# Graph layer in fp32: four message units multiplied as rounded parts, and the last tail's steps placed anew

### Which function is being tuned?

```python
# x [4096,128], adj [4096,4096], W [128,128], all fp32
h = relu(layernorm(x))
x = x + adj @ (exp(-evals * t)[:, None] * (adj.T @ h))        # spectrum, then diffusion
h = relu(layernorm(x))
msg = h @ W + B
sens = exp(-(1/adj - 1)**2 / 0.5)
x = x + where(adj < 1, sens, 0) @ msg                          # messages
```

### What was edited?

Of the message units of chunks 3 to 6, the units 262, 263 and 264 (chunk 3 whole, chunk 4 first half) and 269 (chunk 6 second half) are multiplied in parts: the weights get a hi and a lo part as diffusion units have, the messages of chunks 3, 4 and 6 get parts in node_hi and node_lo, and each unit becomes 12 matmuls of 256 columns in fp32r. Three ScalarE copies and three VectorE subtractions of 128x512 are added for the messages' parts, four of 128x1024 each for the units' parts. The tail of the last chunk, which had most steps at unit 263, has them at 265, with the relu at 268 and the bias at 270.

```diff
--- before.py
+++ after.py
@@ -89,6 +89,8 @@
 OWN_EARLY = [(f, at) for f in (1, 2, 3) for at in (14, 18, 22, 26)]
 
 MESSAGES_IN = {5: 0, 6: 1, 7: 2}
+SPLIT_PARTS = ((3, 0), (3, 1), (4, 0), (6, 1))
+MESSAGES_SPLIT = sorted({m for m, _ in SPLIT_PARTS})
 UNITS = stream()
 AT = {unit: u for u, unit in enumerate(UNITS)}
 SEG_END = [AT[SPECTRUM, f, TILE_ORDER[f][-1], (bank + count) // PIECES - 1] for f, (bank, count) in enumerate(SEGMENTS)]
@@ -116,7 +118,7 @@
 
 def is_whole(u):
     kind = UNITS[u][0]
-    return kind == MESSAGE or kind == SPECTRUM and UNITS[u][2] in WHOLE_TILES[UNITS[u][1]] or \
+    return kind == MESSAGE and UNITS[u][1:] not in SPLIT_PARTS or kind == SPECTRUM and UNITS[u][2] in WHOLE_TILES[UNITS[u][1]] or \
         kind == DIFFUSE and UNITS[u][2] in WHOLE_GROUPS
 
 
@@ -167,20 +169,27 @@
     return steps | ({"hi": u + 10, "lo": u + 10} if f == len(SEGMENTS) - 1 else {"hi": u + 12, "lo": u + 13})
 
 
+LAST_LAGS = {"copy": 4, "turn": 1, "add": 4, "stats": 4, "aggr": 4, "ln": 4, "exp": 4, "nr1": 4, "nr2": 4,
+             "rstd": 4, "shift": 4, "centre": 4, "turn_h2": 6, "relu": 7, "msg": 7, "bias": 9}
+
+
 def tail_at(m):
 
 
     u = CHUNK_END[m]
     if m == LAST:
-        steps = {step: u + 2 for step in ("copy", "add", *LN_LAGS, "centre", "relu", "bias")}
-        return steps | {"turn": u + 1, "turn_h2": u + 6, "msg": u + 7}
+        return {step: u + lag for step, lag in LAST_LAGS.items()} | {"hi": None, "lo": None}
     if m in (0, LAST - 1):
         steps = {"copy": u + 5, "turn": u + 2, "add": u + 6, "stats": u + 7, "aggr": u + 7, "ln": u + 11, "exp": u + 11,
                  "nr1": u + 11, "nr2": u + 11, "rstd": u + 12, "shift": u + 12, "centre": u + 16,
-                 "turn_h2": u + 13, "relu": u + 18, "msg": u + 16, "bias": u + 19}
+                 "turn_h2": u + 13, "relu": u + 18, "msg": u + 16, "bias": u + 19, "hi": None, "lo": None}
+        if m in MESSAGES_SPLIT:
+            steps |= {"hi": u + 21, "lo": u + 22}
         return steps
     steps = {"copy": u + 5, "turn": u + 3, "add": u + 8, "centre": u + 24, "turn_h2": u + 22, "relu": u + 28,
-             "msg": u + 26, "bias": u + 31}
+             "msg": u + 26, "bias": u + 31, "hi": None, "lo": None}
+    if m in MESSAGES_SPLIT:
+        steps |= {"hi": u + 35, "lo": u + 36}
     return {step: u + 9 + lag for step, lag in LN_LAGS.items()} | steps
 
 
@@ -336,6 +345,8 @@
     h2t_ready = sem("h2t_ready")
     msg_summed = sem("msg_summed")
     msg_ready = sem("msg_ready")
+    msg_hi_ready = sem("msg_hi_ready")
+    msg_parted = sem("msg_parted")
     mag_done = sem("mag_done")
     ln_done = sem("ln_done")
     inv_done = sem("inv_done")
@@ -633,6 +644,11 @@
                     act.wait_ge(h2_turned, m + 1)
                     nc.scalar.activation(rows[:, m % 2], ps[:, H2_BANK, :].rearrange("p (b c) -> p b c", b=BLOCK),
                                          ACT.Relu).then_inc(h2t_ready, 1)
+                for m in here(TAIL_AT, "hi", u):
+
+                    act.wait_ge(msg_ready, m + 1)
+                    nc.scalar.activation(block_of(node_hi, MESSAGES_SPLIT.index(m)), messages_of(m), ACT.Copy)\
+                        .then_inc(msg_hi_ready, 1)
                 for j in here(WEIGHT_AT, "ln", u):
 
                     act.wait_ge(mag_done, j + 1)
@@ -756,6 +772,11 @@
                                             ps[:, MSG_BANK, :].rearrange("p (b c) -> p b c", b=BLOCK),
                                             b_sb[:, :].unsqueeze(1).broadcast_to([P, BLOCK, C]),
                                             ALU.add).then_inc(msg_ready, 1)
+                for m in here(TAIL_AT, "lo", u):
+                    nth = MESSAGES_SPLIT.index(m)
+                    dve.wait_ge(msg_hi_ready, nth + 1)
+                    nc.vector.tensor_tensor(block_of(node_lo, nth), messages_of(m), block_of(node_hi, nth).bitcast(F32),
+                                            ALU.subtract).then_inc(msg_parted, 1)
                 for j in here(WEIGHT_AT, "mag", u):
 
                     wait_own(dve, j)
@@ -833,13 +854,31 @@
                 if kind == MESSAGE:
                     pe.wait_ge(msg_ready, a + 1)
                 if kind == MESSAGE:
+                    tiles = [(k, (k - PIECES * b) * BANK) for k in range(PIECES * b, PIECES * (b + 1))]
+
+                    def multiply(half, k, still, moving, part, parts):
+                        return nc.tensor.matmul(ps[:, MESSAGE_BANKS[half], :BANK // HALVES], still, half_of(moving, half),
+                                                start=(a, k, part) == (0, 0, 0),
+                                                stop=(a, k, part) == (LAST, BLOCK - 1, parts - 1))
+                    if not is_whole(u):
+                        first = BLOCK * MESSAGES_SPLIT.index(a)
+                        pe.wait_ge(msg_parted, MESSAGES_SPLIT.index(a) + 1)
+                        wait_hi(pe, u)
+                        for half in range(HALVES):
+                            for k, at in tiles:
+                                moving = hi_of(u)[:, at:at + BANK]
+                                multiply(half, k, node_hi[:, first + k, :], moving, 0, 3)
+                                multiply(half, k, node_lo[:, first + k, :], moving, 1, 3)
+                        wait_lo(pe, u)
+                        for half in range(HALVES):
+                            for k, at in tiles:
+                                last = multiply(half, k, node_hi[:, first + k, :], lo_of(u)[:, at:at + BANK], 2, 3)
+                        last.then_inc(unit_used, 1)
+                        return
                     wait_source(pe, u)
                     for half in range(HALVES):
-                        for k in range(PIECES * b, PIECES * (b + 1)):
-                            moving = source(u)[:, (k - PIECES * b) * BANK:(k - PIECES * b + 1) * BANK]
-                            last = nc.tensor.matmul(ps[:, MESSAGE_BANKS[half], :BANK // HALVES], messages_of(a)[:, k, :],
-                                                    half_of(moving, half), start=(a, k) == (0, 0),
-                                                    stop=(a, k) == (LAST, BLOCK - 1))
+                        for k, at in tiles:
+                            last = multiply(half, k, messages_of(a)[:, k, :], source(u)[:, at:at + BANK], 0, 1)
                         if u == END - 1:
                             last.then_inc(out_summed, 1)
                     if u < END - 1:
```

### What did one profiled run look like?

How to read it: one execution, slowest core, us unless ns; L and a number is a source line. 1 busy time by engine, 2 the same in 40 slices (tenths; PEclk the granted TensorE clock), 3 DMA queues, 4 the chain that set the end, 5 groups by cost and what they waited for, 6 DMA issues and landing times.

```text
span 443.5 us, 7467 instructions; the slowest of 8 cores (439.0 to 443.5 us)
## 1 busy us (share of the span) xinstructions
PE 427.4 (96%) x1898; PEld 331.8 (75%) x1898; DVE 361.2 (81%) x511; ACT 355.3 (80%) x448; POOL 0.8 (0%) x8
## 2 busy tenths in 40 slices
PE   1999999999999999999999999999999999999997
PEld 1545547778888878888887787878878787887886
DVE  1545646898899998999979999999999879798421
ACT  3555747789999989999998899998999989699220
POOL 0000000000000000000000000000000000000000
PEclk9999999999999999999999999999999999999999
DMA  7999999999999999999898969999999999993000
GB/s 207 324 309 345 316 337 331 337 322 335 327 313 337 328 321 316 303 330 343 292 300 280 302 244 304 320 342 323 340 321 330 346 338 313 336 328 154 1 1 24
DMA packets 36184, 128.82 MB, mean 290 GB/s; under 512 B 4272, under 2 KB 4784, under 8 KB 36144
## 3 DMA queue, kind: packets, MB, share of 16 engines
q1 hardware_dynamic: 36144, 128.35, 88.0%
HBM read 128.07 MB, written 0.26 MB: 289 GB/s over the span
## 4 chain that ended last, share of the span: by engine, by line
PE 83%; DMA 10%; DVE 3%; ACT 2%; issue 1%; DVEq 0%; SPq 0%; ACTq 0%
PE ps L868 21%; PE ps L862 20%; PE ps L863 20%; DMA raw<-adj_nat 9%; PE ps L855 8%; PE ps L840 6%; PE ps L883 3%; PE ps L800 2%; PE ps L912 2%; DMA x<-x_in 1%; ACT own L573 1%; ACT hi L653 1%; DVE lo_slot L786 1%; DVE own L774 0%; DVE node_hi L786 0%
## 5 line engine op out<-in xcount | busy, mean ns | idle before, releaser
L653 ACT ACTIVATE hi<-raw 128x1024 fp32r<-128x1024 f32 x212 | 217.4, 1051 | 38.5 <-DMA raw<-adj_nat 19.9
L862 PE MATMUL ps<-hi,s_hi 128*128 128x512 f32 x240 | 99.0, 413 | 0.0
L863 PE MATMUL ps<-hi,s_lo 128*128 128x512 f32 x240 | 93.7, 391 | 0.0
L786 DVE TENSOR_TENSOR lo_slot<-raw,hi 128x1024 fp32r<-128x1024 f32 x72 | 87.8, 1219 | 5.7 <-ACT hi L653 4.5
L862 PE MATMUL ps<-hi,node_hi 128*128 128x512 f32 x214 | 88.0, 411 | 0.6 <-ACT hi L653 0.6
L863 PE MATMUL ps<-hi,node_lo 128*128 128x512 f32 x214 | 83.5, 390 | 0.0
L863 PEld LDWEIGHTS ps<-hi,s_lo 128*128 128x128 f32 x240 | 45.2, 188 | 10.2 <-issue 1.7
L862 PEld LDWEIGHTS ps<-hi,s_hi 128*128 128x128 f32 x240 | 45.1, 188 | 10.2 <-issue 1.7
L862 PEld LDWEIGHTS ps<-hi,node_hi 128*128 128x128 f32 x214 | 40.2, 188 | 13.5 <-issue 6.0
L786 DVE TENSOR_TENSOR node_lo<-raw,hi 128x1024 fp32r<-128x1024 f32 x35 | 42.7, 1219 | 9.1 <-PE ps L868 7.7
L786 DVE TENSOR_TENSOR s_hi<-raw,hi 128x1024 fp32r<-128x1024 f32 x34 | 41.5, 1221 | 9.0 <-ACT hi L653 8.4
(11 more groups left out here) (78 smaller groups left out, 534.2 us busy)
## 6 DMA issues: line engine op xcount, KB each, us to landing
raw<-adj_nat SPq DMA_DIRECT2D x128, 512.0 KB, 10.5
raw<-adj_t SPq DMA_DIRECT2D x112, 512.0 KB, 7.8
x<-x_in SPq DMA_DIRECT2D x3, 512.0 KB, 14.1
x<-x_in SPq DMA_DIRECT2D x2, 256.0 KB, 5.9
out<-x SPq DMA_DIRECT2D x2, 128.0 KB, 1.7
w_sb<-w_in SPq DMA_DIRECT2D x1, 64.0 KB, 6.8
b_sb<-b_in SPq DMA_DIRECT2D x1, 64.0 KB, 9.2
ev_sb<-evals SPq DMA_DIRECT2D x1, 16.0 KB, 11.1
```

Of the source, the lines that this page charges most:

```text
L653: nc.scalar.activation(hi_of(u), source(u), ACT.Copy).then_inc(hi_done, 1)
L786: nc.vector.tensor_tensor(lo_of(u), source(u), hi_of(u).bitcast(F32), ALU.subtract).then_inc(lo_done, 1)
L862: nc.tensor.matmul(ps[:, bank, :], still_hi[:, tile, :], moving, start=first, stop=False)
L863: nc.tensor.matmul(ps[:, bank, :], still_lo[:, tile, :], moving, start=False, stop=False)
```

### How long did it take before?

| | value |
|---|---|
| time, median of 3 runs | 446.31 us (446.22 to 446.44) |
| the profiled execution's own time | 445.1 us |
| its span on the slowest core (1) | 443.5 us |
| spans of the eight cores | 439.0 to 443.5 us |
| granted TensorE clock | 0.999 to 1.000 of full speed on all cores |
| busy on the slowest core: PE, DVE, ACT | 427.4, 361.2, 355.3 us |
| chain that ended last | PE 83%, DMA 10%, DVE 3%, ACT 2% |
| ScalarE makes a unit's hi part (L653) | 1051 ns |
| VectorE makes a unit's lo part (L786) | 1216 to 1221 ns |
| DMA issued by the kernel | 128.35 MB, 88.0% of 16 queues' span |

### Did it help?

The edit hardly moved the run time (-0.44%).

| | before | after |
|---|---|---|
| first comparison, median | 446.52 us (16 runs) | 444.76 us (16 runs) |
| ratio | | 0.9956 (0.994 to 0.9971): 1.96 us less (1.3 to 2.7) |
| the profiled execution's own time | 445.1 us | 445.29 us |
| its span on the slowest core | 443.5 us (core 1) | 443.8 us (core 3) |
| busy PE, DVE, ACT on that core | 427.4, 361.2, 355.3 us | 426.2, 367.8, 361.3 us |

What follows compares the result with a forecast made beforehand. The prediction took TensorE, an unbroken chain at full clock from about 300 us to the end, as the bound. Four cheaper units and two allowances, -1.35 + 0.1 + 0.1, gave about -1.15 us: 445.15 us, range 444.6 to 446.1.

Steps and rivals of the forecast that it cites:

- the stretch that it priced: From about 300 us to the end: an unbroken chain of TensorE pieces at full clock, each costing its TensorE time.
- Split units cost 1.36 to 1.44 us: Message units in parts: 12 matmuls at 0.113 to 0.12 us, saving 0.29 to 0.37 us each, four 1.2 to 1.5.
- the strongest case against: Split units: 12 unhidden weight loads of 0.19 us make 2.3 us per unit, giving 448.5 us; chance of slower 0.06.
- The added work of ScalarE and VectorE for chunk 3's message parts: Near 365 us: some 0.6 us more ScalarE and 0.7 us more VectorE work, expected to cost 0 to 0.4 us.
- Three shorter units ahead of the last chunk's second turn uncover no wait: Last tail: centring ends at 429.15 us, its turn began only at 431.2, so no wait appears.
- The last split unit (number 269), right behind the last product with W, loses 0 to 0.2 us: Last tail: unit 269's parts and the bias behind them are ready only just in time, 0 to 0.2 us lost.
- The allowances of 0.2 us in all: The two +0.1 us terms set against the saving, after possible losses near 365 us and at unit 269.
- the unit price of 0.12 us: Split message units: upper price of one 256-column matmul, if a fixed part stays; 0.113 us if simply halved.
- that sum (-1.35 + 0.1 + 0.1): Whole kernel: saving of four split units plus two allowances for losses, about -1.15 us, giving 445.15 us.

### Why was the prediction too small: right on the units, blind to what lies outside the stretch that it priced?

The forecast was 1.15 us faster, 445.15 us with a range from 444.6 to 446.1; measured were 1.96 us (1.3 to 2.7), which puts the kernel at 444.35 us. The direction was right, the size too small, and the range too narrow below.

**Main cause of the gain: a message unit in rounded parts takes less TensorE time than a whole one, 1.44 instead of 1.73 us.** From the first message unit (number 218) to the last products TensorE never waits, so this goes straight into the time. With the four units in parts, the stretch from the first message unit to the end of the span shrank from 90.90 to 89.81 us in the mean of the eight cores. With the same new places of the last tail and the same message parts, but the units multiplied whole, it was 90.89 us, and the ratio to the kernel before 0.9998 (0.9981 to 1.0014).

Point by point:

- *Split units cost 1.36 to 1.44 us.* Right, at the upper edge. Twelve matmuls of 256 columns with a weight load each went by every 0.12 us, 1.44 us for a unit, 0.29 us less than 8 records of 0.216 us. So the weight loads were hidden, and the strongest case against (12 loads of 0.19 us each in the open, 448.5 us) did not happen: the 0.19 us are what a load's record lasts, not the distance from one to the next. The Trainium skill, page "TensorE: Matmul & The Clock Gate", section "LDWEIGHTS (loading the stationary operand)", puts a load at its columns divided by 1.2 in ns, an estimate of 107 ns for 128. By that rule a load fits into the 0.12 us from one matmul of 256 columns to the next, and the trace agrees.
- *The added work of ScalarE and VectorE for chunk 3's message parts, near 365 us where both are full, costs 0 to 0.4 us.* It cost nothing. VectorE was busy for 20.00 of 20 us there, and from the first message unit to the first split one (number 262) it was 68.02 us before and after. The lo part behind the added 0.68 us of VectorE was ready at 366.81 us and used at 367.88.
- *Three shorter units ahead of the last chunk's second turn uncover no wait.* Right: the centring, which the turn needs, ends 2.0 us before TensorE gets there.
- *The last split unit (number 269), right behind the last product with W, loses 0 to 0.2 us.* From it to the end 0.23 us were gained where another split unit gained 0.29: 0.06 lost, and not at its own parts, which came in time, but behind it, where unit 270 starts just as the bias of the last messages is done. The allowances of 0.2 us in all were spent on almost nothing, and the unit price of 0.12 us took about as much away. From the first message unit on the forecast was 1.15 us and 1.09 was measured.
- *The step that failed: that sum (-1.35 + 0.1 + 0.1) was given as the change of the whole time.* All that lies outside the stretch it priced was put at nothing, without a reason. When the two kernels were timed once more, they differed by 1.98 us of mean device time: 1.09 from the first message unit on, 0.29 beyond the span, and 0.60 +-0.33 ahead of the first message unit (+- is a standard error). The device time minus the slowest core's span was 1.84 us (1.56 to 2.19) before and 1.55 us (1.52 to 1.58) after. Forty satisfied waits added to TensorE's program in the kernel before, where it had nothing to do, brought that from 1.88 to 1.60 us and the ratio to 0.9974 (0.9952 to 0.9995). With those waits in both kernels, the change is worth 1.11 +-0.40 us of device time. The change itself adds 16 matmul records, 16 weight loads and 8 waits to TensorE's program. So about 0.3 us of the measured gain is what 40 more instructions in TensorE's program bring without any change of the arithmetic.
- *What stays open.* The average core's span was 1.50 +-0.12 us shorter, 0.41 more than the 1.09, and 0.32 more if all three series of the shorter TensorE program on that chip are taken together (53 executions, 445.36 us); with the waits added to the kernel after it was 1.28 +-0.13 us shorter than in the kernel before, 0.19 more; with the waits added to the kernel before 0.34 +-0.14. These may be one effect of the longer program ahead of the first message unit, or chance: a copy of the kernel before differed from it by 0.25 us. The slowest of eight cores adds a spread of its own (0.3 us of standard error in twelve executions). A part of 0.2 to 0.6 us of the measured 2 us is thus neither shown to be the change's nor shown not to be.

Why the program's length matters can be followed part of the way. The traces have 18 packets of 16,384 bytes on the first instruction queue, on every core of every kernel. In the kernels whose device time goes 1.84 to 1.90 us beyond the span the last of them starts 1.1 to 1.7 us after the last instruction of the span, in those where it goes 1.49 to 1.60 us beyond, 5.8 to 9.5 us before it, and forty waits in TensorE's program alone moved it from the one side to the other. The Trainium skill, page "Runtime: NRT & Kernel Launch", section "Instruction fetch mechanics", says that each engine fetches its instructions by DMA in blocks of 256, 16 KiB each, the next while it executes the current one, and calls the cost of a block's boundary mostly hidden; the size agrees with the packets. The same page of the Trainium skill, section "The launch sequence", has a closing barrier of about 1.5 us that waits for all engines. By these, an engine whose last block comes only after its last instruction of the span would hold up that barrier. That is an inference: the late packet goes with some 0.3 us more, and with the wide spread, in every series here, but no trace shows what the engines do beyond the span, nor that the steady 1.55 us are this barrier.

### What carries over to other kernels?

Where TensorE is the chain to the end, price a rewritten matmul by the distance between starts in a row of the same width, and check such a price in a stretch that starts at a mark behind all disturbed transfers: 1.09 us was readable to 0.05 us there in the mean of eight cores, while the medians of whole runs needed dozens of executions for 2 us. Filling work in a tail must have its own inputs issued ahead of the tail's steps on the helper engines; with the last tail's steps left at their old unit numbers, ahead of the split units' parts, 1 us of gain became 8 us of loss. When a change of a fraction of a per cent alters the number of instructions, compare it with the old kernel padded to that length before its gain is put down to the work saved, and look in the trace whether the last instruction packet falls before or after the last instruction.

### What was not expected of the hardware?

- Forty waits that were already satisfied, added to TensorE's program, changed the device time beyond the span from 1.88 (1.55 to 2.29) to 1.60 us (1.57 to 1.64), and moved the last packet of the first instruction queue from 1.1 to 1.7 us behind the last instruction to 6.7 to 7.1 us ahead of it. The whole kernel was 0.26% (0.05 to 0.48) faster, of which only those 0.28 us, 0.06%, are clear of what a copy of one kernel can differ by.
- In the kernel whose last tail kept its old places, 7.0 us without a matmul cost 2.7 us more afterwards: the granted clock was 0.50 (1.2 of 2.4 GHz) from 428 to 438 us, two units of 1.44 us took 2.70 and 2.56 us, and the three whole ones behind them 0.3 us longer.
